# The attention projection of a two-layer conditioned transformer, as three rounded products

**Profile.** How to read it: one execution, slowest core, us unless ns; L and a number is a source line. 1 busy time by engine, 2 the same in 40 slices (tenths; PEclk the granted TensorE clock), 3 DMA queues, 4 the chain that set the end, 5 groups by cost and what they waited for, 6 DMA issues and landing times.

```text
span 835.0 us, 19961 instructions
## 1 busy us (share of the span) xinstructions
PE 810.6 (97%) x7536; PEld 699.3 (84%) x7536; DVE 681.7 (82%) x1581; ACT 519.4 (62%) x972; POOL 400.3 (48%) x435
## 2 busy tenths in 40 slices
PE   8979999999999999999898999999999999999998
PEld 7858888889888888988777879798988979888877
DVE  6887897988979888897888968888787888878851
ACT  3637648475674857568384584847658484674843
POOL 4442927456382754729457281532616153261605
PEclk9989999999999999999999999999999999999999
DMA  9401040110303003040300301001010100100000
GB/s 310 132 3 50 2 141 1 43 60 2 101 2 103 1 23 82 1 102 1 106 26 2 106 1 55 2 2 55 2 55 2 55 2 2 54 2 26 2 26 26
DMA packets 32975, 36.87 MB, mean 44 GB/s; under 512 B 2224, under 2 KB 30640, under 8 KB 32880
## 3 DMA queue, kind: packets, MB, share of 16 engines
q1 hardware_dynamic: 32880, 35.60, 14.5%
HBM read 27.08 MB, written 8.52 MB: 43 GB/s over the span
## 4 chain that ended last, share of the span: by engine, by line
PE 73%; DVE 11%; ACT 6%; issue 5%; POOL 3%; DMA 2%; SPq 0%; ACTq 0%; DVEq 0%; POOLq 0%
PE bank_l L541 18%; PE bank_l L377 8%; PE bank_t L377 7%; PE bank_o L488 6%; PE bank_s L377 5%; PE bank_t L449 5%; PE bank_s L436 5%; PE bank_o L477 4%; PE bank_o L377 4%; PE bank_o L464 3%; ACT hid_full L1162 3%; PE bank_l L515 2%; DVE tmp_mod L762 2%; PE bank_s L431 2%; DVE row_max L842 2%
## 5 line engine op out<-in xcount | busy, mean ns | idle before, releaser
L1404 POOL TENSOR_TENSOR hid_lo<-hid_full,hid_hi 128x512 fp32r<-128x512 f32 x126 | 160.2, 1301 | 82.6 <-ACT hid_hi L1174 82.6
L541 PE MATMUL bank_l<-w_hi,hid_hi 128*128 128x256 f32 x464 | 137.7, 297 | 0.0
L541 PE MATMUL bank_l<-w_lo,hid_hi 128*128 128x256 f32 x464 | 128.6, 277 | 0.0
L541 PE MATMUL bank_l<-w_hi,hid_lo 128*128 128x256 f32 x464 | 128.6, 277 | 0.0
L1137 ACT ACTIVATE probs<-probs 128x512 f32<-128x512 f32 x128 | 75.5, 626 | 45.1 <-DVE probs L845 45.0
L842 DVE TENSOR_REDUCE row_max<-bank_s 128x8 f32<-128x512 f32 x128 | 87.7, 685 | 10.4 <-PE bank_s L436 9.0
L1142 ACT ACTIVATE probsT<-bank_t 128x512 f32<-128x512 f32 x128 | 69.6, 598 | 42.1 <-PE bank_t L449 42.0
L845 DVE TENSOR_TENSOR probs<-bank_s,row_max 128x512 f32<-128x512 f32 x128 | 88.5, 692 | 4.4
L541 PEld LDWEIGHTS bank_l<-w_hi,hid_hi 128*128 128x128 f32 x464 | 87.3, 188 | 2.0 <-DVE x_attn L897 0.2
L541 PEld LDWEIGHTS bank_l<-w_lo,hid_hi 128*128 128x128 f32 x464 | 87.7, 189 | 0.0
L541 PEld LDWEIGHTS bank_l<-w_hi,hid_lo 128*128 128x128 f32 x464 | 87.1, 188 | 0.0
(11 more groups left out here) (161 smaller groups left out, 2067.8 us busy)
## 6 DMA issues: line engine op xcount, KB each, us to landing
x_in<-in_x SPq DMA_DIRECT2D x8, 512.0 KB, 6.4
gate_a<-gate_table SPq DMA_DIRECT2D x16, 256.0 KB, 4.3
gate_m<-gate_table SPq DMA_DIRECT2D x16, 256.0 KB, 5.1
between_layers<-x_attn SPq DMA_DIRECT2D x8, 512.0 KB, 5.8
x_in<-between_layers SPq DMA_DIRECT2D x8, 512.0 KB, 5.1
out<-x_attn SPq DMA_DIRECT2D x7, 512.0 KB, 3.2
stage<-in_w SPq DMA_DIRECT2D x2, 1024.0 KB, 10.1
early<-in_wada SPq DMA_DIRECT2D x1, 1024.0 KB, 8.1
```

Of the source, the lines that this page charges most:

```text
L541: mm = pe.matmul(bank[:, 0:D], hid[x][:, c, t * P:(t + 1) * P], w2[w][:, c, :], start=(c == x == w == 0), stop=(c == MC - 1 and x == 1))
L1404: pool.tensor_tensor(hid[1][:, c, :], hid_full[:, c % 4, :], hid[0][:, c, :].bitcast(F32), ALU.subtract).then_inc(hid_lo_done, 1)
```

**Old kernel.**

| | before |
|---|---|
| time, median of 3 runs | 835.98 us (835.89 to 836.23) |
| the profiled execution: time, span | 836.75 us, 835.0 us |
| TensorE busy | 810.6 us (97%), 7536 matmul records |
| VectorE busy | 681.7 us (82%), 1581 instructions |
| ScalarE busy | 519.4 us (62%), 972 instructions |
| GpSimd busy | 400.3 us (48%), 435 instructions |
| chain that ended last | PE 73%; DVE 11%; ACT 6%; issue 5%; POOL 3%; DMA 2% |

**Reference program.**

```python
xn = _layernorm(x, g1, be1)
xm = xn * (1.0 + sc_a[:, None, :]) + sh_a[:, None, :]
x = x + gt_a[:, None, :] * _attention(xm, Wqkv, Wproj, bproj)
xn = _layernorm(x, g2, be2)
xm = xn * (1.0 + sc_m[:, None, :]) + sh_m[:, None, :]
h = jax.nn.gelu(xm @ W1 + b1, approximate=False)
x = x + gt_m[:, None, :] * (h @ W2 + b2)
# in _attention
attn = jax.nn.softmax(scores, axis=-1)
out = jnp.einsum('bhqk,bhkd->bhqd', attn, v)
out = out.transpose(0, 2, 1, 3).reshape(b, t, c)
return out @ Wproj + bproj
```

**Change tried.** The projection's weights and its left operand are parted into hi and lo. The division writes a full tile; ScalarE copies it rounded (`attn_hi`), VectorE subtracts (`attn_rest`; in step 0 GpSimd for tiles 1 to 3), and TensorE sums three products. In a steady step the projections of tiles 1 and 2 stand behind the transposes that came after them before, and that of tile 3 behind the first query product of the next step. The pieces of `down` around tiles 2 and 3 are cut 2 and 6 instead of 4 and 4. Tile 3's `add_down` moves ahead of the last `add_projection`.

```diff
 # TensorE
 def project(n, l, t):
-    wait(pe, attnT_ready, NT * n + t + 1)
-    for k in range(KT):
-        mm = pe.matmul(bank_o[0][:, 0:D], attnT[:, k, t * P:(t + 1) * P], wproj[l][:, k, :], start=(k == 0), stop=(k == KT - 1))
+    for x, w in ((0, 0), (0, 1), (1, 0)):
+        if w == 0:
+            wait(pe, (attn_hi_done, attn_lo_done)[x], NT * n + t + 1)
+        for k in range(KT):
+            mm = pe.matmul(bank_o[0][:, 0:D], attn_part[x][:, t % 2, k, :], wproj[l][w][:, k, :], start=(k == x == w == 0), stop=(k == KT - 1 and x == 1))
     mm.then_inc(proj_done, 1)
 # qkv: inside the loop over query and key products
+                        if j == c == 0 and n > 0:
+                            project(n - 1, (n - 1) // NB, NT - 1)
 # step, after the scores
+                down(m, lm, 0)
                 both(probs_transposes, 1)
+                down(m, lm, 1, 0, 4)
                 pv(n, 1)
                 spread_recips(n, 1)
+                down(m, lm, 1, 4, MC)
+                both(probs_transposes, 2)
                 project(n, l, 1)
-                both(probs_transposes, 2)
-                    down(m, lm, 2, 0, 4)
+                down(m, lm, 2, 0, 2)
                 pv(n, 2)
                 spread_recips(n, 2)
-                    down(m, lm, 2, 4, MC)
+                down(m, lm, 2, 2, MC)
+                both(probs_transposes, 3)
+                transposes_a(st.nxt[0], after_step=n)
                 project(n, l, 2)
-                for s in (6, 7):
-                    probs_transposes(n, s)
-                    transposes_a(st.nxt[0], after_step=n)
-                    down(m, lm, 3, 0, 4)
+                down(m, lm, 3, 0, 2)
                 pv(n, 3)
                 spread_recips(n, 3)
-                    down(m, lm, 3, 4, MC)
-                project(n, l, 3)
+                down(m, lm, 3, 2, MC)
 # VectorE
 def divide(n, t):
+    wait(dve, attn_lo_done, NT * n + t - 1)
-    dve.tensor_tensor(attnT[:, :, t * P:(t + 1) * P], num, spread[:, :, :], ALU.mult).then_inc(attnT_ready, 1)
+    dve.tensor_tensor(attn_full[:, t % 2, :, :], num, spread[:, :, :], ALU.mult).then_inc(attnT_ready, 1)
+def attn_rest(n, t):
+    wait(dve, attn_hi_done, NT * n + t + 1)
+    dve.tensor_tensor(attn_part[1][:, t % 2, :, :], attn_full[:, t % 2, :, :], attn_part[0][:, t % 2, :, :].bitcast(F32), ALU.subtract).then_inc(attn_lo_done, 1)
 # step
                     if g == 1:
                         shift(n, 4)
+                        attn_rest(n, 0)
                         shift(n, 5)
                     if g in (2, 3):
                         recips(n, g)
+                        attn_rest(n, g - 1)
                     if st.mlp and g > 1:
                         add_down(m, lm, bm, g - 2)
                     meanwhile(g)
+                    if g == 4:
+                        add_down(m, lm, bm, NT - 1)
+                        attn_rest(n, 3)
                     add_projection(n, l, b, g - 1)
 # ScalarE
+def attn_hi(n, t):
+    wait(act, attnT_ready, NT * n + t + 1)
+    wait(act, proj_done, NT * n + t - 1)
+    act.activation(attn_part[0][:, t % 2, :, :], attn_full[:, t % 2, :, :], ACT.Copy).then_inc(attn_hi_done, 1)
```

More of the change, by code:

```diff
@@ L100, in build @@
         wqkv = [sb(f"wqkv_{part}", [P, KT, 3 * D], F32R) for part in ("hi", "lo")]
-        wproj = [sb(f"wproj{l}", [P, KT, D]) for l in range(2)]
+        wproj = [[sb(f"wproj{l}_{part}", [P, KT, D], F32R) for part in ("hi", "lo")] for l in range(2)]
         w1 = [sb(f"w1_{part}", [P, KT, MLP], F32R) for part in ("hi", "lo")]
@@ L136, in build @@
         spread = sb("spread", [P, KT, P])
-        attnT = sb("attnT", [P, KT, BT])
+        attn_full = sb("attn_full", [P, 2, KT, P])
+        attn_part = [sb(f"attn_{part}", [P, 2, KT, P], F32R) for part in ("hi", "lo")]
         gated_a = sb("gated_a", [P, 2, D])
@@ L147, in build @@
         rstd_m = sb("rstd_m", [P, NT])
-        with nc.sbuf_tensor("early", [P, (6 + 3 + 4) * 2 * D], F32) as early:
+        with nc.sbuf_tensor("early", [P, (6 + 3 + 4 + 2) * 2 * D], F32) as early:
             pass
@@ L155, in build @@
         parts, at = [], 0
-        for cols_k in (6 * D, 3 * D, MLP):
+        for cols_k in (6 * D, 3 * D, MLP, D, D):
             parts.append(early[:, at:at + KT * cols_k].rearrange("p (k n) -> p k n", k=KT))
             at += KT * cols_k
-        wada, stage_wqkv0, stage_w1_0 = parts
+        wada, stage_wqkv0, stage_w1_0 = parts[:3]
+        wproj_full = parts[3:]
         stage_wqkv = [stage_wqkv0, stage[:, 0:KT * 3 * D].rearrange("p (k n) -> p k n", k=KT)]
@@ L210, in build @@
         attnT_ready = sem("attnT_ready")
+        attn_hi_done, attn_lo_done = sem("attn_hi_done"), sem("attn_lo_done")
+        wproj_hi, wproj_lo = sems("wproj_hi"), sems("wproj_lo")
         proj_done = sem("proj_done")
@@ L296, in _ @@
             for l in range(2):
-                sp.dma_start(wproj[l][:, :, :], a[f"wproj{l}"].rearrange("(k p) n -> p k n", p=P)).then_inc(wproj_loaded[l], 16)
+                sp.dma_start(wproj_full[l][:, :, :], a[f"wproj{l}"].rearrange("(k p) n -> p k n", p=P)).then_inc(wproj_loaded[l], 16)
             load_stage(stage_w1[0], "w1_0", w1_loaded[0])
@@ L480, in project @@
             def project(n, l, t):
-                first_use(wproj_loaded[l])
+                first_use(wproj_lo[l], 1)
                 if n == t == 0:
@@ L574, in mods_l1_and_fold @@
                 for k in range(KT):
-                    mm = pe.matmul(bank_l[0][:, 0:D], bv_wide[:, k, :], wproj[1][:, k, :], start=(k == 0), stop=(k == KT - 1))
+                    mm = pe.matmul(bank_l[0][:, 0:D], bv_wide[:, k, :], wproj_full[1][:, k, :], start=(k == 0), stop=(k == KT - 1))
                 mm.then_inc(fold_done, 1)
@@ L616, in first_attention @@
                 product(3)
-                project(0, 0, 3)
             def last_attention(n, l, m, lm):
@@ L691, in step @@
                     return
-                if st.mlp:
-                    down(m, lm, 0)
+                down(m, lm, 0)
                 both(probs_transposes, 1)
-                if st.mlp:
-                    down(m, lm, 1, 0, 4)
+                down(m, lm, 1, 0, 4)
                 pv(n, 1)
                 spread_recips(n, 1)
-                if st.mlp:
-                    down(m, lm, 1, 4, MC)
+                down(m, lm, 1, 4, MC)
+                both(probs_transposes, 2)
                 project(n, l, 1)
-                both(probs_transposes, 2)
-                if st.mlp:
-                    down(m, lm, 2, 0, 4)
+                down(m, lm, 2, 0, 2)
                 pv(n, 2)
                 spread_recips(n, 2)
-                if st.mlp:
-                    down(m, lm, 2, 4, MC)
+                down(m, lm, 2, 2, MC)
+                both(probs_transposes, 3)
+                transposes_a(st.nxt[0], after_step=n)
                 project(n, l, 2)
-                for s in (6, 7):
-                    probs_transposes(n, s)
-                if st.nxt:
-                    transposes_a(st.nxt[0], after_step=n)
-                if st.mlp:
-                    down(m, lm, 3, 0, 4)
+                down(m, lm, 3, 0, 2)
                 pv(n, 3)
                 spread_recips(n, 3)
-                if st.mlp:
-                    down(m, lm, 3, 4, MC)
-                project(n, l, 3)
+                down(m, lm, 3, 2, MC)
             bv_wide = cols[:, COLS["bv"][0]:COLS["bv"][0] + KT].unsqueeze(2).to_broadcast([P, KT, P])
@@ L963, in first_attention @@
                 shift(0, 4)
+                attn_rest(0, 0)
                 shift(0, 5)
@@ L973, in first_attention @@
                 add_projection(0, 0, 0, 1)
-                modulate_a(1, 0, 1)
-                tile_stats_m(0, 1)
                 row_sums(0, 3)
                 recips(0, 3)
-                rest(1, hi_done_a, lo_done_a)
+                modulate_a(1, 0, 1)
                 add_projection(0, 0, 0, 2)
                 divide(0, 3)
+                rest(1, hi_done_a, lo_done_a)
+                tile_stats_m(0, 1)
                 tile_stats_m(0, 2)
@@ L1002, in last_attention @@
                 row_sums(n, 3)
+                attn_rest(n, 1)
                 recips(n, 3)
@@ L1006, in last_attention @@
                 divide(n, 2)
+                attn_rest(n, 2)
                 add_projection(n, l, b, 2)
@@ L1073, in afterwards @@
                         variances_m(n, 1)
-                        if st.mlp:
-                            add_down(m, lm, bm, NT - 1)
                 row_sums(n, 0)
@@ L1152, in read_spread, with wproj_rounded @@
                 act.activation(spread[:, :, :].rearrange("p a (s q) -> p s a q", s=2), recip_bank(n).rearrange("p (s a q) -> p s a q", s=2, a=2), ACT.Copy).then_inc(spread_ready, 1)
+            def attn_hi(n, t):
+                wait(act, attnT_ready, NT * n + t + 1)
+                wait(act, proj_done, NT * n + t - 1)
```

(43 more changed lines are left out.)

**Outcome.** Slower: a run takes 7.1% more time than it did.

The kernel went from 836.0 us to 895.99 us (median of 6 runs, 893.79 to 897.94): 1.0709 times the time before, 95% interval 1.0689 to 1.0729, slower by about 60 us. The profiled execution spans 895.6 us.

The account below looks back on a forecast made before the run. TensorE, busy 97% of the span, was taken to set the end. Terms of 0.6 + 1.2 + 1.0 less 0.2 to 0.4 us a step gave 31 to 36 us over 14 steps, taken as 29: 865 us, between 846 and 876.

Parts of the forecast that it names:

- The forecast's sum: Steady step: 0.6 + 1.2 + 1.0, less 0.2 to 0.4 saved elsewhere, given as 2.2 to 2.6 us a step.
- second tile's division to the next batch's transposes: Transposes start 0.3 to 0.9 us later after the division; 0.6 us in the sum.
- transposes to the query product on the modulated rest: Later modulation makes TensorE's query product wait longer for the modulated rest; 1.2 us a step reaches TensorE.
- from there to the MLP's transposes: Last projection, 0.7 us plus about 0.3 us waiting for its rest, no longer fills time ahead; 1.0 us.
- MLP's transposes to the second tile's division: Remainder of the step, counted as 0.2 to 0.4 us saved elsewhere.
- The order, foreseen: Third tile's add waits for the moved projection; modulation starts about 3.1 us after the transposes' start, not 1.4.
- The gain, foreseen: On TensorE, six rounded matmuls take 0.68 us against 0.87 per projection; about 0.18 us a tile saved.
- the first tile's rest: On VectorE, a subtraction priced like the division's 0.42 us or a little less, hidden in later idle time.
- ahead of the transposes: Rests and the wait for the rounded copy cost about 1 us; TensorE arrives 1 us sooner.
- the discount: Over 14 steps, 31 to 36 us lowered to 29, as some of the waits will overlap.

**Why the forecast had the side right and the size wrong.**

The forecast was slower by 29 us, 865 us in a range of 846 to 876; the kernel took 896.

**What happened.** TensorE was full before, and VectorE had no pause from the second tile's division to the next step's query product. The change put work on both ends of that stretch. There are two causes of nearly equal weight. One is the rests, the four subtractions a step on VectorE that make the lo half of the attention tiles: with them taken out of the change it fell from 1.0709 to 1.0312 times the time before (33 us). The other is the new order of the projections on TensorE: with the order alone, and the plain product kept, the kernel took 1.0409 (34 us). The cheaper product gives back about 8 us (1.0409 to 1.0312, between the two kernels without rests). 34 - 8 + 33 is the 59 us; it is one path from before to after and so comes out by itself. That the two causes add up is shown apart from it: the rests cost 33 us with the new order and 35 with the second and third tile's projections put back (1.0044 to 1.0465). With rests and order both undone, save the last projection in the next step, 1.0044 was left.

The forecast's sum had a term for each of three stretches of the step and one for what is left of it. It adds up to 2.4 to 2.6 us, not 2.2 to 2.6, as it was written down; that is not what failed. Against it, the steady steps of before and after:

| stretch of the step | forecast, us | layer 0 | layer 1 |
|---|---|---|---|
| second tile's division to the next batch's transposes | +0.6 | +1.34 | +0.62 |
| transposes to the query product on the modulated rest | +1.2 | +1.61 | +0.99 |
| from there to the MLP's transposes | +1.0 | +0.90 | +0.98 |
| MLP's transposes to the second tile's division | -0.2 to -0.4 | +1.37 | +0.50 |
| the step | 2.2 to 2.6 | +5.22 | +3.09 |

**The order, foreseen.** It was said that the third tile's add would wait for a projection that now stands behind the next transposes, so that the modulation would start 3.1 us after them and not 1.4, and that 1.2 us would reach TensorE. The modulation starts 3.11 us after them in the trace; 1.6 us reached TensorE in layer 0 and 1.0 in layer 1. This one move alone, made in the kernel before, cost 1.027 times the time (23 us), and undone in the change it took the kernel from 1.0709 to 1.0406 (25 us). That the last projection fills no wait any more was foreseen at 1.0 us a step and measured at 0.9 and 1.0 (from the product on the modulated rest to the MLP's transposes: 4.77 to 5.67 us, 4.67 to 5.65).

**The gain, foreseen.** 0.18 us a tile from the rounded product: without a wait it took 0.70 us against 0.87, so 0.17. The Trainium skill, page "FP8 and Floating Point Precision", section "TensorE Precision Notes", counts a true float32 product as four passes through the array; three are left here, so it is on the side of the small gain that the trace shows.

**Where it failed most: the first tile's rest.** The sum ended "less 0.2 to 0.4 saved elsewhere". From the MLP's transposes to the second tile's division the step got longer instead, by 1.37 us in layer 0 and 0.50 in layer 1. Taken as 0.3 us saved, this term makes up 17 of the 23 us by which fourteen such steps exceed the middle of the sum. The forecast priced every rest like the division, 0.42 us, and let the first go into VectorE's idle time. It is the only rest in that stretch; it stands between two shifts of the softmax, and there it took 1.42 us. Timeline of VectorE after, then of GpSimd, TensorE and ScalarE:

```profile
248.66 0.69 DVE L842 TENSOR_TENSOR probs<-bank_s,row_max 128x512 f32<-128x512 f32 x1
249.26 1.42 DVE L868 TENSOR_TENSOR attn_lo<-attn_full,attn_hi 128x256 fp32r<-128x256 f32 x1
250.61 0.68 DVE L839 TENSOR_REDUCE row_max<-bank_s 128x8 f32<-128x512 f32 x1
251.32 0.69 DVE L842 TENSOR_TENSOR probs<-bank_s,row_max 128x512 f32<-128x512 f32 x1
...
253.36 1.23 DVE L887 TENSOR_TENSOR x_attn<-gated_a,x_in 128x256 f32<-128x256 f32 x1
```

```profile
247.70 5.36 POOL L1450 TENSOR_TENSOR hid_lo<-hid_full,hid_hi 128x512 fp32r<-128x512 f32 x4 [0.30 <-ACT hid_hi L1194]
```

```profile
252.07 0.39 PE L437 MATMUL bank_s<-causal,both_halves 64*128 64x512 bf16 x2 [0.46 <-DVE probs L842]
...
259.66 0.44 PE L470 MATMUL bank_o<-ident,wide 128*128 128x128 f32 x2 [0.51 <-ACT wide L1157]
```

```profile
259.19 0.41 ACT L1157 ACTIVATE wide<-recip 128x256 f32<-128x256 f32 x1 [1.36 <-DVE recip L852]
259.51 1.14 ACT L1147 ACTIVATE probs<-probs 128x512 f32<-128x512 f32 x2
260.56 0.36 ACT L1162 ACTIVATE spread<-bank_o 128x256 f32<-128x256 f32 x1
```

TensorE's next scores need the shift that the rest delays (0.46 us, in both layers), and over 7 us later it waits 0.51 us more, in layer 0, for the widened reciprocals, which hang on the same list of VectorE. So the spread reciprocals start 0.97 us later after the MLP's transposes than before (29.00 to 29.97 us) in layer 0 and 0.49 in layer 1. In layer 0 the division follows them by 1.29 us and not by 0.89 (145.06 to 145.95): ScalarE, held up by the same late reciprocals, still has two exponentials to do ahead of its copy. Without the rests the stretch up to the spread reciprocals is 28.94 us, as before, and the division follows by 0.89 us. VectorE had 1.79 us of idle time just ahead of the division (at 260.95), but that doesn't help: what TensorE needs comes before it. The four rests together cost 2.6 us a step in layer 0 and 1.7 in layer 1; the estimate had about 1 us.

**Where it failed: ahead of the transposes.** The forecast gave the rests and the wait for the rounded copy about 1 us between the second tile's division and the transposes, and took part of it off again because TensorE would arrive 1 us sooner: 0.6 went into the sum. The first half holds. With the rests taken out of the change the stretch falls by 1.0 us in both layers (9.52 to 8.53 us, 8.56 to 7.54). The second half failed in layer 0, where the stretch grew by 1.34 us (8.18 to 9.52): VectorE sets its length, and TensorE, arriving sooner, only stood 2.11 us. The 0.3 us over the rests there are not isolated. They are not the moved second projection, since with the second and third tile's projections put back the stretch is as long, 9.54 us with rests and 8.60 without. In layer 1 the growth was the 0.6 us forecast, but by other terms, 1.0 for the rests and 0.4 less without them, so that hit was luck.

**Where it failed: the discount.** From 31 to 36 us the forecast went down to 29, "as some of the waits will overlap". They did not: order and rests added up, as said. The table shows how: the added waits lie in stretches of the step that follow each other, and every stretch grew.

**A smaller part: the clock.** The granted clock is 0.987 of full speed on average, 0.996 before. Two stretches of the windows view of after, which shows per engine busy us and instructions, then the granted clock:

```profile
155.00:160.00 5.00, 2.89 (x26) 2.65 (x26) 4.61 (x19) 1.97 (x5) 2.21 (x3) 1.00 0.00 0
160.00:165.00 5.00, 5.00 (x57) 4.67 (x58) 2.79 (x7) 0.10 (x1) 0.00 (x0) 0.66 0.01 3
```

Behind a pause of 2.11 us TensorE ran for part of the second stretch at the lower of its two levels, 1.2 GHz, and the step took 55.09 us instead of 54.50, so 0.6 us. Seven of the fourteen steps hold such a stretch (granted clock 0.97 over the step), the other seven none, among them two of layer 0 with the same pause of 2.11 us; before, one step has one. Three steps of layer 0 at 0.97 took 0.4, 0.6 and 1.0 us more than one at 1.00, so an estimate for all seven is 3 to 7 us. Part of the 12 us of added busy time is of this kind: in layer 0 TensorE is busy 51.0 us in such a step and 49.7 in one at 1.00, against 49.2 before; the rest of the 12 was not isolated. How much of the 60 us is the clock's was not isolated; the two steps compared above, before and after, are all at a granted clock of 1.00 and longer by 5.2 and 3.1 us nonetheless.

**What to carry to other kernels.**

Where one engine is full, look along the lists of the others for the stretch without a pause that feeds it: work added in that stretch, or a result moved behind the point where that list needs it, cost its full time in each step of layer 0 here, whatever idle time the same engine had later. Moving an operation back on the bottleneck's list "to give its operand time" also moves everything that consumes its result; ask first who waits for the output. And price an added operation with its neighbours on the other engines in mind, not by the same shape elsewhere.

**What the runs showed of the hardware.**

The same subtraction (128x256, two operands in SBUF, the on-chip memory) took 0.36 to 0.50 us in most places and 1.42 us while GpSimd ran its 128x512 subtractions back to back: in all fifteen steps, of layer 0 (at 249.26) and of layer 1 alike, and again in the two other runs that keep the rests. Its shortest, median and longest in ns, and its first and last start, over the whole of after:

```profile
L868 DVE TENSOR_TENSOR attn_lo<-attn_full,attn_hi x61: 360/425/1423, 42.1 to 861.6; 128x256 fp32r<-128x256 f32 x61
```

The first tile's add, which also reads two tiles in SBUF, took 1.23 us beside the same GpSimd work (at 253.36), against 0.75 in the kernel before (335.96) and 0.42 where GpSimd stood idle (272.79). The reductions and the shift beside them, which read PSUM, the matmuls' memory, kept their 0.68 and 0.69 us. The Trainium skill, page "SBUF — State Buffer", section "SBUF: two separate sides", says that VectorE and GpSimd share a pair of ports as an exclusive lock, which a VectorE operation with two SBUF inputs needs against a GpSimd operation that reads SBUF, and that the loser waits for the whole instruction. The trace agrees: the extra 1.0 us is less than one GpSimd subtraction of 1.3 us (5.36 us for 4). No run moved the rest away from GpSimd's work, so the cause of these 1.0 us is argued, not shown.
